# Casts to bf16 moved from VectorE to ScalarE, and weight loads with other guards, in a transformer kernel on eight cores

## The edit

All casts of the four layer norms and the casts to XS go from VectorE (`tensor_copy`) to ScalarE (`copy`), in the same place of the program. ZB, ZB2 and ZB3 become eight regions each, and some regions are taken before others are freed, so that they lie elsewhere in the arena. In the FFN norm the cast of a chunk waits for that chunk's residual add alone, and no longer for the last adds of both PSUM groups. In an FFN layer the loads of the v weights and of the q and k weights wait for what TensorE and ScalarE had been given at the head of the layer, and no longer for the casts and the spills of the layer's input; the first matmuls of the projection take over the wait for the spills. In layer 1 the casts to XS wait for all TensorE work emitted before.

```diff
+                    for c in range(NF):
+                        ar.alloc(f"ZBc{c}", 4 * 1024)
+                    ar.alloc("SQ", 4 * 1024)
                     ar.free("WOS")
                     for c in range(NF):
                         ar.free(f"OT{c}")
...
-                            tz = vop(lambda e, zf=zb_list[fc], xf=xr_list[fc]:
-                                     e.tensor_copy(zf[:], xf[:]),
+                            tz = sop(lambda e, zf=zb_list[fc], xf=xr_list[fc]:
+                                     e.copy(zf[:], xf[:]),
                                      waits=[waits_per_chunk[fc]])
...
-                                    tt = vop(lambda e, c=c: e.tensor_copy(XS[c][:], XF[c][:]),
-                                             waits=[xf_ready[c]])
+                                    tt = sop(lambda e, c=c: e.copy(XS[c][:], XF[c][:]),
+                                             waits=[xf_ready[c]] + list(xg))
                                 else:
-                                    vop(lambda e, c=c: e.memset(XS[c][:, 0:1], 0.0),
-                                        waits=[xf_ready[c]])
-                                    tt = vop(lambda e, c=c:
-                                             e.tensor_copy(XS[c][:, 1:T], XF[c][:, 0:T - 1]))
+                                    tv = vop(lambda e, c=c: e.memset(XS[c][:, 0:1], 0.0),
+                                             waits=[xf_ready[c]] + list(xg))
+                                    tt = sop(lambda e, c=c:
+                                             e.copy(XS[c][:, 1:T], XF[c][:, 0:T - 1]),
+                                             waits=[xf_ready[c]] + list(xg))
+                                    tt = [tt, tv]
...
+                            ar.alloc("SQL", 4 * 1024)
+                            ar.alloc("SQL2", 4 * 1024)
+                            ar.alloc("QKS2", 4 * 1024)
+                            ar.alloc("GWL", 8 * 1024)
+                            pre_guard = [p.now("T"), p.now("S")]
...
-                            xs_tok = make_xs(XS, XF, xf_ready) + list(region_free)
+                            xs_tok = make_xs(XS, XF, xf_ready,
+                                             xg=[p.now("T")] if l > 0 else []) \
+                                + list(region_free)
...
                             tok_wvl = dma("gpsimd",
...
-                                          waits=xs_tok, stream="gwv")
+                                          waits=pre_guard, stream="gwv")
...
-                                            waits=[st["cons"]] + xs_tok,
+                                            waits=[st["cons"]] + pre_guard,
...
-                                                 waits=[tok_w, st["pg_free"], xs_tok[fc]])
+                                                 waits=[tok_w, st["pg_free"], xs_tok[fc]] +
+                                                       (list(region_free)
+                                                        if oc < 2 and fc == 0 else []))
...
-                                tz = vop(lambda e, c=fc: e.tensor_copy(ZB2[c][:], XFl[c][:]),
-                                         waits=[attn_res[fc], grpw[0], grpw[1]])
+                                tz = sop(lambda e, c=fc: e.copy(ZB2[c][:], XFl[c][:]),
+                                         waits=[attn_res[fc]])
...
-                            tguard = p.now("T")
+                            tguard = [p.now("T"), p.now("V")]
...
-                                tz = vop(lambda e, c=fc: e.tensor_copy(ZB3[c][:], XZ[c][:]),
+                                tz = sop(lambda e, c=fc: e.copy(ZB3[c][:], XZ[c][:]),
                                          waits=[z_done[fc],
                                                 tguard if fc == 0 else None])
```

More of the change, by code:

```diff
@@ L733, in build_nc @@
                         ar.free(f"OT{c}")
-                    ar.alloc("ZB", 32 * 1024)
-                    ar.alloc("SQ", 4 * 1024)
-                    ZB = [ar.view("ZB", 0, 128, c * T, T, BF16) for c in range(NF)]
+                    ZB = [ar.view(f"ZBc{c}", 0, 128, 0, T, BF16) for c in range(NF)]
                     SQ = ar.view("SQ", 0, 128, 0, T, BF16)
@@ L797, in build_nc, with make_xs @@
                     if LVL >= 4:
-                        ar.free("ZB")
+                        for c in range(NF):
+                            ar.free(f"ZBc{c}")
                         ar.free("SQ")
-                        def make_xs(XS, XF, xf_ready):
+                        def make_xs(XS, XF, xf_ready, xg=()):
                             xs_tok = []
@@ L837, in emit_ffn_layer @@
                                 ar.alloc(f"vL{i}", 520 * 2)
[L838 to L841, removed]
                             for i in range(4):
@@ L1228, in emit_ffn_layer @@
                                 ar.free(f"vL{i}")
+                            ar.free("EXTL"); ar.free("EXTL2")
+                            ar.free("PTL")
+                            for c in range(NF):
+                                ar.alloc(f"HB{c}", 4 * 1024)
+                            for c in range(NF):
+                                ar.alloc(f"ZB2c{c}", 4 * 1024)
+                            ar.alloc("SQ2", 4 * 1024)
                             for c in range(4):
                                 ar.free(f"OTL{c}")
[L1231 to L1236, removed]
+                            ar.free("LWO")
                             HB = [ar.view(f"HB{c}", 0, 128, 0, T, BF16) for c in range(NF)]
-                            ZB2 = [ar.view(f"ZB2", 0, 128, c * T, T, BF16) for c in range(NF)]
+                            ZB2 = [ar.view(f"ZB2c{c}", 0, 128, 0, T, BF16) for c in range(NF)]
                             SQ2 = ar.view("SQ2", 0, 128, 0, T, BF16)
@@ L1315, in emit_ffn_layer @@
                             tap(f"HB_l{l}", HB, hb_done)
-                            ar.free("ZB2"); ar.free("SQ2")
+                            for c in range(NF):
+                                ar.free(f"ZB2c{c}")
+                            ar.free("SQ2")
                             ar.alloc("W1S", 4 * 1024)
@@ L1477, in build_nc @@
                         if LVL >= 6:
-                            ar.alloc("ZB3", 32 * 1024)
+                            for c in range(NF):
+                                ar.alloc(f"ZB3c{c}", 4 * 1024)
                             ar.alloc("SQ3", 4 * 1024)
                             XZ = XFl1
-                            ZB3 = [ar.view("ZB3", 0, 128, c * T, T, BF16) for c in range(NF)]
+                            ZB3 = [ar.view(f"ZB3c{c}", 0, 128, 0, T, BF16) for c in range(NF)]
                             SQ3 = ar.view("SQ3", 0, 128, 0, T, BF16)
                             z_done = mlp_res1
-                            tguard = p.now("T")
+                            tguard = [p.now("T"), p.now("V")]
                             tok_sq3 = None
                             for fc in range(NF):
-                                tz = vop(lambda e, c=fc: e.tensor_copy(ZB3[c][:], XZ[c][:]),
+                                tz = sop(lambda e, c=fc: e.copy(ZB3[c][:], XZ[c][:]),
                                          waits=[z_done[fc],
```

## The program it belongs to

```python
# x: (8, 2048, 1024) f32
x = _layernorm(x + attn(x))            # 16 heads of 64, rope, full softmax
x = _layernorm(x + ffn(x))
# ffn: two layers, each
h = shift_token(x)                     # second half of the features one token later
q, k, v = split(h @ wqkv)              # 8 heads of 64
q, k = rotary_xpos(l2norm(q) * qs, l2norm(k) * ksc)
x = x + local_attention(q, k, v) @ wo  # windows of 512, each looks one back
h = shift_token(x)
h = (h - mean(h)) / sqrt(var(h) + 1e-5) * lg + lb
a, g = split(h @ w1 + b1)              # hidden size 2730
x = x + (a * gelu(g)) @ w2 + b2
```

## The kernel as it stood

| | before |
|---|---|
| time, median of 2 runs | 5864.74 us (5835.65 to 5893.83) |
| the profiled execution's own time | 5836.06 us |
| span of the profile (slowest core) | 5834.5 us |
| TensorE (PE) busy | 3921.9 us, 67% |
| VectorE (DVE) busy | 1818.6 us, 31% |
| ScalarE (ACT) busy | 1472.3 us, 25% |
| GpSimd (POOL) busy | 184.3 us, 3% |
| mean granted TensorE clock | 0.65 |

### Profiler output for the unedited kernel

How to read it: one execution, slowest core, us unless ns; L and a number is a source line. 1 busy time by engine, 2 the same in 40 slices (tenths; PEclk the granted TensorE clock), 3 DMA queues, 4 the chain that set the end, 5 groups by cost and what they waited for, 6 DMA issues and landing times.

```text
span 5834.5 us, 40250 instructions; the slowest of 8 cores (5813.5 to 5834.5 us)
## 1 busy us (share of the span) xinstructions
PE 3921.9 (67%) x12064; PEld 1297.2 (22%) x12064; DVE 1818.6 (31%) x1970; ACT 1472.3 (25%) x1768; POOL 184.3 (3%) x247
## 2 busy tenths in 40 slices
PE   5777767776777647455563888877455563788884
PEld 3321111111111212111111333322111111333332
DVE  3922121212121245643343011024744434011025
ACT  2024444444444036122221000007122221000001
POOL 0000000000000000000000110100000000100100
PEclk8875555555555757555566888888555556888886
DMA  5100000000000321200000231331200000221231
GB/s 142 18 15 0 0 0 0 0 0 0 0 0 0 72 74 35 65 1 1 1 0 7 22 35 15 32 79 40 65 1 1 1 1 4 22 30 20 22 81 58
DMA packets 179136, 140.18 MB, mean 24 GB/s; under 512 B 139632, under 2 KB 164336, under 8 KB 170480
## 3 DMA queue, kind: packets, MB, share of 16 engines
q0 software_dynamic: 163088, 51.43, 8.3%
q1 hardware_dynamic: 15840, 86.17, 4.1%
HBM read 155.44 MB, written 33.55 MB: 32 GB/s over the span
## 4 chain that ended last, share of the span: by engine, by line
PE 51%; DVE 24%; ACT 14%; issue 6%; DMA 3%; DVEq 1%; ACTq 0%; SPq 0%; POOL 0%; POOLq 0%
PE PGA L336 29%; PE PGB L336 22%; ACT ARENA L621 5%; DVE rowbuf L1162 2%; DVE rowb L1162 2%; DVE rowbuf L638 2%; DVE rowb L638 2%; ACT ARENA L1133 2%; DVE ARENA L1374 2%; ACT ARENA L1371 1%; DVE ARENA L1433 1%; DVE m_f L1096 1%; DVE rowbuf L1009 1%; DVEq L200 1%; DVE m_bf L1099 1%
## 5 line engine op out<-in xcount | busy, mean ns | idle before, releaser
L336 PE MATMUL PGA<-ARENA 128*128 128x512 bf16 (+5 forms) x4832 | 1725.5, 485 | 573.9 <-ACT ARENA L621 122.5
L336 PE MATMUL PGB<-ARENA 128*128 128x512 bf16 (+5 forms) x4832 | 1592.3, 453 | 142.7 <-ACT ARENA L599 26.2
L336 PEld LDWEIGHTS PGA<-ARENA 128*128 128x128 bf16 (+2 forms) x4832 | 525.8, 118 | 1649.3 <-issue 1365.9
L336 PEld LDWEIGHTS PGB<-ARENA 128*128 128x128 bf16 (+2 forms) x4832 | 499.9, 111 | 1078.9 <-issue 729.6
L638 DVE RECIPROCAL rowbuf<-PGA 1x1024 f32<-1x1024 f32 x16 | 104.8, 6552 | 1119.1 <-PE PGA L336 1119.1
L1374 DVE TENSOR_TENSOR ARENA<-PGA,ARENA 128x2048 bf16<-128x2048 f32 x44 | 100.8, 2291 | 955.3 <-ACT ARENA L1371 955.3
L621 ACT ACTIVATE ARENA<-PGA 128x1024 bf16<-128x1024 f32 x256 | 262.1, 1024 | 525.4 <-PE PGA L336 514.8
L1371 ACT ACTIVATE ARENA<-PGB 128x2048 f32<-128x2048 f32 x44 | 82.6, 1877 | 1134.1 <-PE PGB L336 1134.0
L336 PE MATMUL PGA<-ones_rb,b1s 1*128 1x512 bf16 x176 | 80.1, 604 | 306.6 <-DVE ARENA L1374 191.5
L336 PE MATMUL PGA<-rowbuf,ones_r 1*64 1x512 f32 (+1 forms) x144 | 134.4, 1065 | 207.0 <-DVE rowbuf L1162 106.7
L621 ACT ACTIVATE ARENA<-PGB 128x1024 bf16<-128x1024 f32 x256 | 262.1, 1024 | 35.5 <-PE PGB L336 12.7
(11 more groups left out here) (177 smaller groups left out, 2788.7 us busy)
## 6 DMA issues: line engine op xcount, KB each, us to landing
ARENA<-spill_x SPq DMA_DIRECT2D x24, 1024.0 KB, 12.8
ARENA<-l_w POOLq DMA_DIRECT2D x88, 256.0 KB, 4.5
spill_x<-ARENA SPq DMA_DIRECT2D x16, 1024.0 KB, 4.2
ARENA<-l_w POOLq DMA_DIRECT2D x16, 704.0 KB, 9.3
ARENA<-x SPq DMA_DIRECT2D x16, 512.0 KB, 4.1
spill_xf<-ARENA SPq DMA_DIRECT2D x8, 1024.0 KB, 6.2
ARENA<-spill_xf SPq DMA_DIRECT2D x8, 1024.0 KB, 21.8
out<-ARENA SPq DMA_DIRECT2D x16, 512.0 KB, 2.8
```

Source lines behind the costliest of these rows:

```text
L336: e.matmul(o, lt, r, start=s1, stop=s2, tile_position=tp),
```

## Expected

TensorE was taken not to limit but to wait at FFN heads and norm statistics. 20 + 15 + 5.8 + 7 - 0.7 = 47 us off 5836.06 gives 5789, said as 5795; 8 in 10 between 5765 and 5845.

## Measured

Faster: a run takes 0.65% less time than it did.

| | before | after |
|---|---|---|
| median | 5838.98 us (42 runs) | 5795.88 us (43 runs) |
| lowest | 5827.55 us | 5786.06 us |
| ratio | | 0.9935, 95% interval 0.9917 to 0.9953 |

The kernel is faster by 0.65% with an interval of 0.47 to 0.83%; on 5839 us that is 38 us (27 to 48). The forecast was 5795 us.

What follows compares the result with a forecast made beforehand.

Steps and rivals of the forecast that it cites:

- 6 us were held back: Whole kernel: some of the gain withheld for waits that come anew, so 5795 us was said instead of 5789.
- Head of layer 0: First projection of layer 0: weights asked for earlier, start hangs on last chunk's spill, about 2131.5 instead of 2151.49; 20 us off.
- Head of layer 1: First projection of layer 1: weights leave near 3901, about 11 us to landing, start near 3913 instead of 3928.61; 15 us off.
- First norm: Statistics of the first layer norm: first cast and square move under the projection before; 5.8 us off.
- FFN norms: Statistics of the two FFN norms: first cast and square move under the projection before; 3.5 us off each, 7 together.
- Last norm: Statistics of the last layer norm: it waits for everything and loses 0.7 us.
- The strongest way to the other side: Norm statistics: casts don't fit the gaps, add 1.91 us for 32 chunks, 61 us; time 5850; no chance of its own given.

## Looking back

### Why the prediction was right

Forecast were 5795 us; the median is 5795.88 us against 5838.98 before, and the ratio 0.9935 (0.9917 to 0.9953). The direction, the places and most of the terms held. That the forecast lies within 1 us is luck: one term was 6.5 us too large, the norms together were about 3 us too small, and 6 us were held back for waits that were not named.

**The main cause.** The weights of the first projections are asked for before the layer's input is ready. Before, TensorE stood idle 61.06 us ahead of the first projection of layer 0, released by a load that had left only after all casts. With the early loads alone, every cast left on VectorE, the head of layer 0 falls from 88.6 to 68.8 us and that of layer 1 from 35.6 to 29.7 us, and the kernel takes 0.9942 (0.9907 to 0.9977) of its time before. With the loads late again and all else as changed, 13.6 and 9.1 us come back. Of 43.5 us that the stages lose, the two heads are 28.2; the other 15.3 are the norms, whose casts start earlier in ScalarE's queue: with the norm casts alone back on VectorE the first norm and the two FFN norms take 36.3, 40.0 and 40.9 us, as before to within 1 us.

**Head of layer 0: forecast 20 us off, measured 19.7.** The start was said to hang on the last spill; the trace names that spill as what releases the projection, 4.1 us after the last normalized chunk. The forecast told the gain with the casts running on ScalarE behind each chunk, as if both were needed. They are not: with these casts back on VectorE the head takes 68.9 us, as after. Casts on ScalarE with late loads bring 6.1 us. The two savings overlap, since the projection reads its chunks one after another.

**Head of layer 1: forecast 15 us off, measured 8.5 (7.1 by the medians of all eight cores).** This is the term that was wrong: the load was given about 11 us to its landing, taken from a row in which it had the DMA engines to itself. Sent early, it moves together with the last spills of the layer's input. The load of the q and k weights then takes 16.4 us instead of 9.8, the spill 10.2 instead of 4.4. With the loads late again both are short, 10.2 and 4.0 us. With the q and k weights ahead of the v weights in the queue the head takes 22.5 us instead of 27.1, and then the spill comes last. In layer 0 the loads take longer too (the q and k weights 21.4 us, core 7), but they are asked for 34 us before the last chunk is ready, and that hides it. The Trainium skill, page "DMA: Bandwidth & Descriptors", section "Queues, rings and completion order", says that each DMA engine takes turns between the queues it has work for; the lengthening on both queues at once agrees with it. Why some cores lengthen more than others (the last spill of this head took 10.6 us on core 7 and 14.0 on core 0) stays open.

**First norm: forecast 5.8 us off, measured 7.1.** The mechanism held: cast and square of the first chunk, and the cast of the second, are done when the projection ends. With the norm casts back on VectorE the stage takes 36.3 us again. The term was too small because the first chunk's matmuls also got faster: they now follow the projection without a pause. Windows of core 7 (stretch, us, busy time of PE, PEld, DVE, ACT, POOL, granted clock, DMA share, GB/s). Before: from the last add to the second square, and its second half alone, with the matmuls:

```profile
2034.40:2042.20 7.80, 2.25 (x9) 0.46 (x9) 7.26 (x6) 1.91 (x1) 0.00 (x0) 0.80 0.00 0
2038.20:2042.20 4.00, 2.23 (x9) 0.41 (x9) 3.69 (x4) 1.84 (x1) 0.00 (x0) 0.61 0.00 0
```

After: from the last add to the second square, and two stretches behind it:

```profile
2029.70:2030.60 0.90, 0.90 (x9) 0.20 (x5) 0.90 (x1) 0.02 (x1) 0.00 (x0) 1.00 0.00 0
2030.60:2034.70 4.10, 1.17 (x9) 0.37 (x8) 1.35 (x1) 3.87 (x3) 0.00 (x0) 0.93 0.00 0
2034.70:2060.00 25.30, 14.61 (x48) 2.64 (x47) 0.00 (x0) 21.98 (x12) 0.00 (x0) 0.50 0.00 0
```

After, the first chunk's matmuls run at the full clock (1.00, 2.4 GHz); before, TensorE had stood idle 3.94 us for the first cast, and the clock fell while they ran (0.61). That is a gain of about 1 us in the first chunk and no more: from the third chunk on the clock is 0.50 (1.2 GHz) after as before.

**FFN norms: forecast 7 us off, measured 8.6.** The mechanism is the same. Before and after, core 7, last add and second square of layer 0's norm:

```profile
3043.71 2.29 DVE L1220 TENSOR_TENSOR ARENA<-ARENA,PGB 128x2048 f32<-128x2048 f32 x1 [1.17 <-PE PGB L336]
...
3052.82 1.91 ACT L1246 ACTIVATE ARENA<-ARENA 128x2048 bf16<-128x2048 bf16 x1 [3.44 <-PE PGB L336]
```

```profile
3009.88 2.29 DVE L1228 TENSOR_TENSOR ARENA<-ARENA,PGB 128x2048 f32<-128x2048 f32 x1 [1.52 <-PE PGA L336]
...
3014.08 1.91 ACT L1256 ACTIVATE ARENA<-ARENA 128x2048 bf16<-128x2048 bf16 x1 [20.41 <-PE PGB L336]
```

9.1 us became 4.2. Dropping the wait for the last adds brings nothing by itself: dropped, but with the casts on VectorE, the two norms take 40.0 and 40.9 us, against 41.0 and 40.9 before. Whether ScalarE's casts would gain with that wait kept was not run. It is likely that they would not: the first cast now starts at 2987.79, 22 us before the last add, and the wait would hold it behind that add. With the casts on ScalarE four different kernels have medians between 35.1 and 37.6 us here, so differences of 2 us between them are not read.

**Last norm: forecast 0.7 us lost, measured 0.4.** Its first cast waits for the last VectorE work in both kernels; it is only longer on ScalarE.

**The strongest way to the other side, that the casts add to each step (5850 us), did not come.** The forecast feared 1.91 us more for each of 32 chunks. ScalarE's cast takes 1.90 us and TensorE keeps the square's buffer for 2.1 to 2.2, so in the first norm the step went from 4.07 to 4.04 us. The margin was small, 0.2 us a step. By the Trainium skill, page "ScalarE: Activation LUTs", section "What ACT_TABLE_LOAD costs", an activation with immediate operands takes 186 ns and 0.833 ns per element; for 2048 elements that is an estimate of 1.89 us, and the cast's 1.90 us in the trace agree.

The stages make 43.5 us in one profiled execution of each kernel; the runs show 38 us with an interval of 27 to 48. The forecast had added up 47 us and held 6 back.

### What to carry to other kernels

A load that needs nothing from the stage before it should be guarded only by the last use of the buffer it overwrites; idle time ahead of the first matmul of a stage, with a DMA as its releaser, points to the ones that are not. Price such a load by what else the DMA engines move at its new time, not by its landing time when alone, and issue first what is needed first (here 22.5 instead of 27.1 us for the head). Moving an operation to an idler engine pays by its place in the queue, not by its speed: here a slower cast (1.90 against 1.23 us) gained where it could start earlier and was hidden (7.1 us in the first norm), and gained nothing where its consumer already waited for something else (the head of layer 0: 68.9 us with either engine).

### What the runs showed of the hardware that was not expected

A spill by SyncE's queue and weight loads by GpSimd's queue in flight together lengthen one another: 4.0 to 10.2 us for 1 MB, 10.2 to 16.4 us for 256 KB behind 1 MB. And the first chunk's nine short matmuls of the statistics ran at a granted clock of 1.00 straight behind the projection, while after a gap of 3.94 us on TensorE the clock fell as they ran (0.61 in their 4.0 us). Either way it was 0.50 from the third chunk on, where each of the two kernels leaves TensorE idle for part of every step.
